# A low-rank gather in two column halves around W's loads, and W's fifth part ahead of Eg in the queue

### What is the reference?

```python
# x (8, 512, 2048), A (64, 2048, 16), B (64, 16, 2048), W (2048, 2048), all float32; ids (8,)
Bx = einsum('bni,bri->bnr', x, B[ids])
y = einsum('bnr,bor->bno', Bx, A[ids])                    # rank 16, per batch
base = einsum('bnd,od->bno', y, W_base) + b_base
probs = softmax(einsum('bnd,ed->bne', y, W_gate))         # 8 experts
route_w = top-2 of probs, normalised, zero elsewhere
h = einsum('bnd,erd->bner', y, A_ffn)                     # rank 16 per expert
delta = einsum('bner,eor->bno', h * route_w[..., None], B_ffn)
out = x + base + delta
```

### What does the change do?

A's gathers are split by columns: first the column chunks 0 to 7 of all eight batches, by the same three queues as before, then, once the first gather has landed, chunks 8 to 15 of all eight from GpSimd's queue, which meanwhile shares the DMA engines with W's parts 2 to 4 from SyncE's. GpSimd reads the two ids of its own first halves first and all eight later. The packing of chunks 8 to 15 waits for the second halves; ScalarE issues the small constants between its two packings. The warm-up has four and a half products of 512 columns in place of seven. W's fifth part (q=1, s=0) is issued ahead of Eg.

```diff
-WARM_UP = 7
+WARM_UP = 4
+FIRST_HALF, SECOND_HALF = slice(0, CH // 2), slice(CH // 2, CH)
...
-        def gather_a(eng, b, index, loaded):
+        def gather_a(eng, b, index, columns, loaded):
             p = place(b)
-            eng.dma_start(a_raw[:, p:p + 1, :, :], A[bass.ds(index, 1)].rearrange("a p c r -> p a c r")).then_inc(loaded, 16)
+            eng.dma_start(a_raw[:, p:p + 1, columns, :], A[bass.ds(index, 1), :, columns].rearrange("a p c r -> p a c r")).then_inc(loaded, 16)
...
@@ sync
             for b, index in load_ids(sp, SP_GATHERS):
-                gather_a(sp, b, index, a_first if b == SP_GATHERS[0] else a_loaded)
+                gather_a(sp, b, index, FIRST_HALF, a_first if b == SP_GATHERS[0] else a_loaded)
...
+            load_w(1, 0)
             sp.dma_start(eg_sb, EgT).then_inc(eg_loaded, 16)
-            load_w(1, 0)
             load_w(1, 1)
@@ gpsimd
             for b, index in load_ids(pool, POOL_GATHERS):
-                gather_a(pool, b, index, a_pooled)
+                gather_a(pool, b, index, FIRST_HALF, a_pooled)
+
+            pool.wait_ge(a_first, 16)
+            for b, index in load_ids(pool, range(BATCH)):
+                gather_a(pool, b, index, SECOND_HALF, a_later)
@@ scalar
             for b, index in load_ids(act, ACT_GATHERS):
-                gather_a(act, b, index, a_loaded)
+                gather_a(act, b, index, FIRST_HALF, a_loaded)
...
-            for s in (1, 3):
+            def pack(s):
                 pack_a(s * QC, (s + 1) * QC, lambda o, i: act.activation(o, i, ACT.Copy)).then_inc(a_act, 1)
 
+            pack(1)
...
+            act.wait_ge(a_later, 16 * BATCH)
+            pack(3)
@@ vector
             pack_a(1, QC, dve.tensor_copy).then_inc(a_dve, 1)
+            dve.wait_ge(a_later, 16 * BATCH)
             pack_a(2 * QC, 3 * QC, dve.tensor_copy).then_inc(a_dve, 1)
@@ tensor
             for n in range(WARM_UP):
                 pe.matmul(out_ps[0][:, :], warm[:, 0:P], warm, start=True, stop=True)
+            pe.matmul(out_ps[0][:, half(0)], warm[:, 0:P], warm[:, half(0)], start=True, stop=True)
```

More of the change, by code:

```diff
@@ L178, in adaln_ffn_kernel @@
         a_pooled = sem("a_pooled")
+        a_later = sem("a_later")
         be_loaded = sem("be_loaded")
```

### What did one profiled run look like?

How to read it: one execution, slowest core, us unless ns; L and a number is a source line. 1 busy time by engine, 2 the same in 40 slices (tenths; PEclk the granted TensorE clock), 3 DMA queues, 4 the chain that set the end, 5 groups by cost and what they waited for, 6 DMA issues and landing times.

```text
span 240.4 us, 2954 instructions
## 1 busy us (share of the span) xinstructions
PE 234.5 (98%) x1139; PEld 100.9 (42%) x1139; DVE 126.8 (53%) x260; ACT 35.1 (15%) x68; POOL 22.2 (9%) x48
## 2 busy tenths in 40 slices
PE   7999999999999999999999999999999999999993
PEld 3443663433543443444343534343344354354441
DVE  0100060200646373394783990986198489569984
ACT  0300001313200400102300103400430000010000
POOL 2000020010011000100020020012001201101000
PEclk9999999999999999999999999999999999999999
DMA  5999999999999999999999999988989985824996
GB/s 202 380 417 421 412 422 416 425 414 421 420 419 424 424 417 420 425 413 307 349 368 427 423 427 426 412 367 282 358 321 357 330 367 241 359 102 184 397 380 262
DMA packets 15680, 88.57 MB, mean 368 GB/s; under 512 B 2162, under 2 KB 4594, under 8 KB 5682
## 3 DMA queue, kind: packets, MB, share of 16 engines
q1 hardware_dynamic: 10082, 58.00, 60.8%
q0 software_dynamic: 4128, 29.62, 30.0%
q10 hardware_dynamic: 1456, 0.75, 1.0%
HBM read 54.82 MB, written 33.55 MB: 368 GB/s over the span
## 4 chain that ended last, share of the span: by engine, by line
PE 93%; DMA 4%; DVE 1%; DVEq 0%; issue 0%
PE out_ps L683 31%; PE g_ps L623 19%; PE g_ps L683 16%; PE bx_ps L652 12%; DMA m_sb<-WT 4%; PE out_ps L609 3%; PE out_ps L638 3%; PE tok_ps L660 3%; PE out_ps L633 2%; PE tok_ps L698 2%; PE bx_ps L666 1%; PE g_ps L638 0%; DVE x_sb L572 0%; PE g_ps L633 0%; DVE z_sb L471 0%; PE tok_ps L706 0%
## 5 line engine op out<-in xcount | busy, mean ns | idle before, releaser
L683 PE MATMUL out_ps<-zt_sb,m_sb 128*128 128x512 f32 x168 | 77.7, 597 | 0.0
L572 DVE SCALAR_TENSOR_TENSOR x_sb<-out_ps,bias_sb,x_sb 128x512 f32<-128x512 f32 x74 | 53.5, 748 | 15.0 <-PE out_ps L683 11.0
L623 PE MATMUL g_ps<-m_sb,a_sb 128*128 128x512 f32 x128 | 57.6, 597 | 0.2
L683 PEld LDWEIGHTS out_ps<-zt_sb,m_sb 128*128 128x128 f32 x168 | 31.0, 190 | 39.1 <-issue 35.5
L683 PE MATMUL g_ps<-zt_sb,m_sb 128*128 128x512 f32 x86 | 41.9, 599 | 0.0
L623 PEld LDWEIGHTS g_ps<-m_sb,a_sb 128*128 128x128 f32 x128 | 23.4, 190 | 29.3 <-issue 26.9
L572 DVE SCALAR_TENSOR_TENSOR x_sb<-g_ps,bias_sb,x_sb 128x512 f32<-128x512 f32 x37 | 27.3, 748 | 13.7 <-PE g_ps L683 12.0
L652 PE MATMUL bx_ps<-x_sb,b_sb 128*32 128x512 f32 x224 | 26.0, 595 | 0.0
L683 PEld LDWEIGHTS g_ps<-zt_sb,m_sb 128*128 128x128 f32 x86 | 15.7, 190 | 19.3 <-issue 17.6
L368 POOL DMA_DIRECT2D out<-x_sb x24 | 12.8, 532 | 102.1 <-DVE x_sb L572 102.1
L411 ACT ACTIVATE m_sb<-out_ps 128x512 f32<-128x512 f32 x28 | 14.5, 603 | 20.0 <-PE out_ps L638 20.0
(11 more groups left out here) (79 smaller groups left out, 102.8 us busy)
## 6 DMA issues: line engine op xcount, KB each, us to landing
x_sb<-xT SPq DMA_DIRECT2D x28, 1024.0 KB, 13.6
out<-x_sb POOLq DMA_DIRECT2D x24, 1024.0 KB, 9.1
m_sb<-WT SPq DMA_DIRECT2D x16, 1024.0 KB, 12.5
out<-x_sb SPq DMA_DIRECT2D x7, 512.0 KB, 2.9
m_sb<-xT SPq DMA_DIRECT2D x3, 1024.0 KB, 15.6
out<-m_sb POOLq DMA_DIRECT2D x3, 1024.0 KB, 8.9
m_sb<-EgT SPq DMA_DIRECT2D x1, 1088.0 KB, 13.5
be_sb<-BeT SPq DMA_DIRECT2D x1, 1024.0 KB, 11.7
```

Source lines behind the costliest of these rows:

```text
L572: dve.scalar_tensor_tensor(out=x, in0=out_bank[OUT_BANK[n]][:, :], scalar=bias_sb[:, c:c + 1], in1=x, op0=ALU.add, op1=ALU.add).then_inc(o ...
L623: mm = pe.matmul(g_ps[q % 2][:, :], a_sb[:, c, :, :].rearrange("p b r -> p (b r)"), w_ring[:, s, i, :], start=(c == 0), stop=(c == CH - 1))
L683: pe.matmul(out_bank[OUT_BANK[n]][:, :], m_sb[:, b // STRIPS, c // QC, b % STRIPS, (c % QC) * P:(c % QC + 1) * P], zt_sb[:, b % Z_SLOTS, : ...
```

### How fast was the old version?

| | |
|---|---|
| median of 3 runs | 242.38 us (242.12 to 242.9) |
| the profiled execution's own time | 242.01 us |
| its span | 240.4 us |
| TensorE (PE) busy | 234.5 us, 98% |
| VectorE (DVE) busy | 126.8 us, 53% |
| ScalarE (ACT) busy | 35.1 us, 15% |
| GpSimd (POOL) busy | 22.2 us, 9% |
| DMA | 88.57 MB, mean 368 GB/s over the span |

### What did the forecast say?

The landing of W's tenth part was taken to bound any gain: 0.6 us to win less 0.8 us for smaller rows is 0.2 us slower. Forecast 242.6 us, between 241.4 and 243.6.

### Faster or slower?

| | before | after |
|---|---|---|
| median | 242.58 us (4 runs, 242.12 to 242.9) | 249.02 us (4 runs, 248.02 to 249.85) |
| span of the profiled execution | 240.4 us | 246.4 us |
| TensorE busy | 234.5 us, 98% | 233.5 us, 95% |

The account below looks back on a forecast made before the run.

Parts of the forecast that it names:

- the first product (near 8.5 us): Start of TensorE's products of W: the first would start near 8.5 us, after A's smaller first halves land and are packed.
- W's tenth part: W's load q=2, s=1: issued at 34.99, landed at 47.1 before, near 47.9 after; TensorE takes it up at about 47.7.
- the queues carry the same bytes in nearly the same order: DMA queues up to W's tenth part: same bytes, nearly same order, so little of the earlier start reaches the end.
- The warm-up was to end near 7.5: TensorE's start: five of fourteen warm-up passes go, about 0.44 us each, so its end moves from 9.68 to near 7.5.
- the 1.0 to 1.2 us allowed: Landing of A's first halves: 0.5 MB less ahead, about 1.3 us at 419 GB/s, taken as 1.0 to 1.2 with smaller packets.
- this wait goes: TensorE's wait for W's fifth part, until 24.08, vanishes as that part comes before Eg's 1.11 MB, 2.7 us of queue.
- W's tenth part as the limit of any gain: At W's tenth part, near 47 us: only 0.6 us can be won, however early TensorE starts.
- the gain of 1.2 us at the start: Start of TensorE's products: 1.2 us survive, giving 241.2 us, if 512 B rows cost no more and the tenth part lands earlier.
- The 0.8 us reckoned for 512 B rows: A's gathers in the queues: 2048 rows of 512 B in place of 1024 of 1 KB cost 0.8 us over 16 engines.

### Why was the prediction wrong?

The prediction was 242.6 us, no clear change, at most 243.6; measured were 249.02 us, 2.65% slower than before (2.23% to 3.07%).

**The main cause is the landing of A's second halves.** TensorE had ended W's second part at 16.67 us and needed chunks 8 to 15 of A for the third. The last of GpSimd's eight gathers was issued at 13.60 and landed at 20.98, and TensorE went on at 21.56. With the second halves issued right behind the first by the three queues, and all else as changed, the kernel took 243.22 us, 0.15% slower than before with an interval of 0.06% faster to 0.36% slower. So when and by whom the second halves are issued accounts for the whole loss.

**Two things made them late.** One is the issue: the wait for the first gather until 6.35, eight id reads until 8.81, eight issues at 0.59 us each until 13.6. The other is the way: with W's third part and all behind it held back, the same gathers from the same queue took 2.4 us (median) and not 6.1, and the last landed at 16.44 although it was issued 0.4 us later. With the gathers issued by SyncE between W's second and third part, the last took 1.7 us and landed at 15.40. TensorE ended W's second part at 16.2 to 16.3 in these two kernels, so gathers that W's parts do not slow come in time, or about 0.6 us late with the packing. But these two kernels took 248.65 us (one run) and 245.35 us, because W's third part came late instead: TensorE waited 4.96 and 3.26 us for it. Only the issue ahead of W's parts 2 to 4 brought the time back. It removed the late issue and the queued parts at once, so no run tells what an early issue beside the queued parts would give. The Trainium skill says in "DMA: Bandwidth & Descriptors", section "Anatomy of one DMA — SWDGE (gpsimd) path", that such a transfer takes about 2.0 us plus its bytes over 436 GB/s, an estimate of 2.15 us for 64 KB; the 2.4 us measured with W's third part and all behind it held back are 0.25 us above that. Under "Queues, rings and completion order" it says that each DMA engine takes turns between its queues by packets; the 6.1 and 7.4 us with 1 MB parts of W queued on the same engines are in line with that, but no run varied the size of W's transfers.

**The clock cost 1.7 to 1.9 us more.** TensorE stood still for 4.88 us, until 21.56; from about 21.9 to 25.4 us the granted clock was 0.50, and 24 passes took 12.23 us, against 10.3 us at the upper level. With products of zeros in the wait it stayed at 1.00, the 24 passes took 10.54 us and the kernel 246.68 us. So the loss is the late landing and its aftermath. In the profiled executions (248.02 against 242.01 us) it is 4.7 us for the later start of W's third part and 1.9 us for the clock, less 0.7 us for the wait for W's fifth part, which went. The other three runs of the changed kernel were about 1 to 2 us longer at a lower mean clock (0.986 in place of 0.993); no trace shows where.

**The step that failed: the prediction had no term for the second halves.** It followed the first product (near 8.5 us) and then went straight to W's tenth part at 47 us, holding that the queues carry the same bytes in nearly the same order. It put the wait for the second halves at nothing, without a reason; the wait was 4.88 us, and 1.9 us of slow passes followed. The diff had two new waits, of VectorE and of ScalarE, for eight gathers, with TensorE behind them, and neither was given a landing time or a time of need. The kernel before allowed a warning (GpSimd's timeline, and the DMA view of the issues between 9 and 21 us):

```profile
4.13 1.22 POOL L233 DMA_DIRECT2D m_sb<-A  x2 [3.54 <-issue]
...
m_sb<-block ACTq DMA_DIRECT2D x1, 64.0 KB, 9.2
```

GpSimd needed 1.22 us to issue two gathers, so about 4.9 us for eight behind a release near 6.5 us; and the 64 KB table that ScalarE issued at 9.78, beside W's parts, took 9.2 us to land. Even a landing 5 us after an issue at 12 would have been at 17, too late for the 16 us at which TensorE, starting near 8.5 to 9, comes to the third part.

**The start.** The warm-up was to end near 7.5 and did at 7.35. The first product was to start near 8.5; it started at 9.57, against 9.74 before. Of the first halves, seven landed by 7.9 us, and ScalarE's third, issued at 5.01, took 4.1 us, until 9.1; it had taken 4.3 us as a 128 KB gather. The packing, at 9.37 before, began at 9.20, and in four edited kernels with the same first halves and warm-up at 8.42, 8.67, 8.71 and 8.93, so the smaller halves gave 0.2 to 0.95 us, and in no trace the 1.0 to 1.2 us allowed. None of it counted, since the next wait ended on a landing.

**W's fifth part ahead of Eg.** The prediction said that this wait goes, and it did. Alone in the kernel before it gave 242.33 us against 242.79, 0.23% faster (0.05% to 0.41%), or about 0.5 us. The chain of before credited 10.6 us to that load, but that is its way from issue to landing. The wait that it caused is read from the passes: from 13.44 on, 32 passes at 0.43 us each would have ended near 27.2, and W's fifth part ended at 27.82, about 0.7 us later.

**W's tenth part as the limit of any gain.** The prediction put its landing at 47.9 us and TensorE's readiness, before, at 47.7, and held that a faster start cannot pass this point. In the changed kernel this never came into play: TensorE ran 6 us late, and the part, issued at 40.97, landed in 7.7 us, well before its turn. With the second halves issued early it did: the part landed at 48.84, and TensorE waited 0.64 us for it with its clock at 1.00. So this part does bound TensorE there, as the prediction said. That it eats up an earlier start is not shown, as that kernel had none: its first product came at 9.75 and its first product of Eg at 28.23, 0.4 us later than before. Its 243.22 us lie near the 242.6 forecast for the whole change, but that is luck in part: the gain of 1.2 us at the start was missing, and the tenth part landed 0.9 us later than the 47.9 forecast. The 0.8 us reckoned for 512 B rows are not shown either: no run changed the row size alone. In the kernel before with only the order of Eg and W's fifth part changed, where the rows are 1 KB, the tenth part took 12.8 us and landed near 48.0, 0.9 us later than before; so a landing near 47.9 needs no smaller rows.

### What carries over to other kernels?

For every wait that a change adds, write down two times before anything else: when the last transfer behind it lands (issue time of the last one, by the pace of the engine that issues it, plus a landing time read from a small transfer that ran beside the same big ones) and when the bottleneck engine comes to need it. The small late transfers here took 6.1 us (median) with megabytes queued beside them and 2.4 us without. What helped was to issue them ahead of the big ones; holding the big ones back only moved the wait to those. And count a stall of the matmul engine of several microseconds with what its clock takes afterwards, here 1.9 us on 4.9.

### What did the runs show of the hardware that was not expected?

- The same 14 warm-up passes took 8.06 us in the profiled execution of the kernel before and 9.20 us in that of the kernel with only the queue order changed: the passes became fast at about 5.2 us in one and about 7.7 us in the other, by the weight loads, which come 0.86 us apart and then 0.43 (the granted clock is given as 1.00 for both, so there the passes tell more than that column). The Trainium skill says in "TensorE: Matmul & The Clock Gate", section "What's actually happening", that the number of slow products at the start varies from run to run of one kernel; these traces, of two kernels with the same warm-up, differ in the same way. Still that second kernel was 0.2% the faster one in its timed runs, and in its trace Eg's products began only 0.16 us later, since TensorE had fewer waits behind the warm-up.
- The length of a wait alone does not tell when the clock falls. In the changed kernel the granted clock stayed at 1.00 through 4.88 us of idle time and fell 0.4 us after TensorE had resumed. In the changed kernel with only the order of Eg and W's fifth part put back it fell near 18.6 us, 2.2 us after TensorE's last product, and with the gathers from SyncE near 19.2, 3.1 us after it. Waits of 2.22 us between warm-up and first product, and of 2.44 us in the kernel with early second halves, left it at 1.00.
- Seven of eight gathers issued within 1.5 us by three queues landed in 2.4 to 3.2 us, and one took 4.1 us. The packing waits for the slowest, so halving the bytes of all eight moved it by only 0.17 us in that execution.
